# Transposes of the next tile's activations placed later in the last quarter of a gate/up iteration

### What does this kernel compute?

```python
def _act_quant(x):
    scale = 127.0 / jnp.clip(jnp.max(jnp.abs(x), axis=-1, keepdims=True), 1e-05)
    xq = jnp.clip(jnp.round(x * scale), -128.0, 127.0) / scale
    return x + jax.lax.stop_gradient(xq - x)
def _bitlinear(x, w):          # _weight_quant: ternary weights times a scale
    return jnp.einsum('bsi,oi->bso', _act_quant(x), _weight_quant(w))
...
# x: (8, 4096, 1024); inner size 4096
x = x + _L0_attn_ref(_layernorm(x, axis=-1), Wq, Wk, Wv, Wo)   # causal, d_k 128
x = x + _L0_ffn_ref(_layernorm(x, axis=-1), w_gate, w_up, w_down)
# ffn: _bitlinear(silu(_bitlinear(x, w_gate)) * _bitlinear(x, w_up), w_down)
```

### Which lines change?

The transposes of the next tile's `xq2`, with their copy, stand ahead of the sixth of the eight row blocks of q3 (`c == 5`) in place of the third (`c == 2`). A row block has four matmuls, so 20 matmuls of q3 stand ahead of the transposes and 12 behind them, in place of 8 and 24. `emit_ychain` for a tile is called at the head of the following iteration and not at the end of its own, and once more behind the loop for the last tile. Nothing is emitted between those two places.

```diff
@@ -800,6 +800,8 @@
         qpair = [0, 1, 1, 0] if i % 2 == 0 else [1, 0, 0, 1]
         fpair = 0 if i % 2 == 0 else 1
         v_xqt = v_xqt_arr[i]
+        if i >= 1:
+            emit_ychain(i - 1)
 
         for qtr in range(4):
             pr = qpair[qtr]
@@ -813,7 +815,7 @@
             first = True
             tt = 0
             for c in range(HC):
-                if qtr == 3 and c == 2 and i + 1 < NT:
+                if qtr == 3 and c == 5 and i + 1 < NT:
                     emit_Ablock(i + 1)
                 for half in range(2):
                     o0 = qtr * 1024 + half * 512
@@ -880,7 +882,7 @@
                 ds_nq[i - 1] = ('DSN', v2)
             if qtr == 1 and i + 1 < NT:
                 chain_blk2(i + 1)
-        emit_ychain(i)
+    emit_ychain(NT - 1)
 
     tw2 = [('S', s_nqh_t[NT - 1]), ('S', pair_free[0][0]), ('V', pair_free[0][1])]
     tt2 = 0
```

### What does the profiler show before the change?

How to read it: one execution, slowest core, us unless ns; L and a number is a source line. 1 busy time by engine, 2 the same in 40 slices (tenths; PEclk the granted TensorE clock), 3 DMA queues, 4 the chain that set the end, 5 groups by cost and what they waited for, 6 DMA issues and landing times.

```text
span 2622.4 us, 25616 instructions; the slowest of 8 cores (2607.0 to 2622.4 us)
## 1 busy us (share of the span) xinstructions
PE 1722.2 (66%) x9618; PEld 890.6 (34%) x9618; DVE 945.8 (36%) x1433; ACT 808.4 (31%) x797; POOL 76.6 (3%) x200
## 2 busy tenths in 40 slices
PE   1333332122212278888888888888888858999999
PEld 1222231122200134333433433433343323444444
DVE  2333335611147544444434444444444420111011
ACT  2333336644422224333334324433332430000000
POOL 1111100000001000000000000000000000000000
PEclk9655555566655599999989999999999978999999
DMA  5666557633358501011011011101101045444453
GB/s 145 193 188 192 193 198 260 221 105 99 99 168 276 175 33 49 25 48 49 33 40 49 32 41 49 49 25 48 49 33 41 33 142 162 160 143 147 160 160 113
DMA packets 74602, 290.08 MB, mean 111 GB/s; under 512 B 10864, under 2 KB 12912, under 8 KB 62192
## 3 DMA queue, kind: packets, MB, share of 16 engines
q1 hardware_dynamic: 42416, 177.29, 22.5%
q10 hardware_dynamic: 19584, 76.55, 7.3%
q0 software_dynamic: 12480, 34.61, 4.3%
HBM read 212.93 MB, written 76.55 MB: 110 GB/s over the span
## 4 chain that ended last, share of the span: by engine, by line
PE 44%; DVE 21%; ACT 11%; issue 10%; DMA 9%; DVEq 3%; POOL 2%; ACTq 0%; POOLq 0%; SPq 0%
PE pb L951 17%; PE pb L820 10%; PE pb L827 10%; DVE h_sb L839 6%; DMA wdqh<-wdq_st 5%; DVE st_cols L844 4%; ACT kres L837 4%; DVE h_sb L766 2%; ACT nqh_sb L284 2%; ACT wdq_st L420 1%; ACT qres L742 1%; DMA x_st<-x 1%; PE pb L504 1%; PE pb L786 1%; PE pb L306 1%
## 5 line engine op out<-in xcount | busy, mean ns | idle before, releaser
L820 PE MATMUL pb<-wgq,qres 128*128 128x512 bf16 x2048 | 809.3, 395 | 24.3 <-DVE h_sb L839 23.1
L827 PE MATMUL pb<-wuq,qres 128*128 128x512 bf16 x2048 | 806.4, 394 | 0.0
L951 PE MATMUL pb<-wdq_sb,nqt_in 128*128 128x512 bf16 x2048 | 444.0, 380 | 24.5 <-DMA nqt_in<-nqh 24.5
L839 DVE SCALAR_TENSOR_TENSOR h_sb<-pb,st_cols,kres 128x1024 f32<-128x1024 f32 x128 | 164.3, 1284 | 574.5 <-ACT kres L837 574.5
L820 PEld LDWEIGHTS pb<-wgq,qres 128*128 128x128 bf16 x2048 | 208.3, 102 | 284.2 <-issue 65.3
L827 PEld LDWEIGHTS pb<-wuq,qres 128*128 128x128 bf16 x2048 | 207.4, 101 | 253.2 <-issue 33.7
L951 PEld LDWEIGHTS pb<-wdq_sb,nqt_in 128*128 128x128 bf16 x2048 | 200.7, 98 | 267.6 <-issue 27.2
L837 ACT ACTIVATE kres<-pb,st_cols 128x1024 f32<-128x1024 f32 x128 | 141.9, 1109 | 410.0 <-PE pb L827 390.1
L504 PE MATMUL pb<-qres,kres 128*128 128x128 bf16 x528 | 52.1, 258 | 238.1 <-ACT pt L522 223.8
L769 ACT ACTIVATE nqh_sb<-h_sb,konst 128x4096 bf16<-128x4096 f32 x32 | 118.7, 3708 | 215.9 <-DVE h_sb L766 215.9
L961 DVE SCALAR_TENSOR_TENSOR out_sb<-pb,c_all,x_in 128x512 f32<-128x512 f32 x32 | 24.0, 751 | 432.7 <-PE pb L951 432.7
(11 more groups left out here) (155 smaller groups left out, 1522.5 us busy)
## 6 DMA issues: line engine op xcount, KB each, us to landing
nqh<-nqt_sb ACTq DMA_DIRECT2D x32, 1024.0 KB, 3.9
nqt_in<-nqh SPq DMA_DIRECT2D x32, 1024.0 KB, 6.9
x_st<-x POOLq DMA_DIRECT2D x38, 512.0 KB, 6.5
x_st<-x1h SPq DMA_DIRECT2D x32, 512.0 KB, 3.9
x_in<-x1h SPq DMA_DIRECT2D x32, 512.0 KB, 7.8
y<-out_sb ACTq DMA_DIRECT2D x32, 512.0 KB, 7.9
wstage<-x POOLq DMA_DIRECT2D x26, 512.0 KB, 6.3
nqh_sb<-wdt SPq DMA_DIRECT2D x19, 512.0 KB, 5.7
```

What stands on the lines that cost most here:

```text
L820: tt = sc.op('t', (lambda c=c, o0=o0, gb=gb, half=half, par=par: (lambda e: e.matmul(gb[:, half * 512:(half + 1) * 512], xqTb[par][:, c * ...
L827: tt = sc.op('t', (lambda c=c, o0=o0, ub=ub, half=half, par=par: (lambda e: e.matmul(ub[:, half * 512:(half + 1) * 512], xqTb[par][:, c * ...
L839: v_stt_q[(i, qtr)] = sc.op('v', (lambda qtr=qtr, ub=ub, i=i: (lambda e: e.scalar_tensor_tensor(h_sb[:, qtr * 1024:(qtr + 1) * 1024], ub, ...
L951: tt = sc.op('t', (lambda c=c, half=half, par=par: (lambda e: e.matmul(dps[par][:, half * 512:(half + 1) * 512], nqt_in[par][:, c * 128:(c ...
```

### What were the times without the change?

| | before |
|---|---|
| time, median of 3 | 2626.14 us (2625.69 to 2627.58) |
| profiled execution, its own time | 2623.91 us |
| span of the slowest core | 2622.4 us (cores 2607.0 to 2622.4) |
| mean granted TensorE clock, core 0 | 0.822 |
| PE / VectorE / ScalarE busy | 1722.2 / 945.8 / 808.4 us |
| L820 and L827, gate and up matmuls | 809.3 + 806.4 us busy, x2048 each |
| L786, transposes of `xq2` | 32.4 us busy, x256; 181.2 us idle ahead of them |
| L766 / L769, requantization | 77.2 us VectorE / 118.7 us ScalarE |

### Did it help?

Faster: a run takes 5.1% less time than it did.

| | before | after |
|---|---|---|
| time, median of 8 | 2625.74 us | 2490.45 us |
| ratio after / before | | 0.9488 (95% interval 0.9476 to 0.95) |
| span of the slowest core | 2622.4 us | 2488.2 us |
| PE busy, L786 | 32.4 us | 21.9 us |
| idle ahead of L786 | 181.2 us | 100.7 us |

The kernel became 135.3 us faster. The last row is worked out from the launches of the ScalarE instruction that writes `xq2`, one a tile. These two lines are the view of source line L742 in the window from 1000 to 2400 us, before and after; the numbers are the durations (ns) and the first and last start. (2093.5 - 1015.2) / 28 = 38.51 us, and (1965.1 - 1009.4) / 28 = 34.13 us.

What follows compares the result with a forecast made beforehand. Bound: one loop of waits, 38.42 us per gate/up tile. Path 2.6 us, with kept clock 4.6 us; at two thirds kept, 31 x 3.9 = 120 us gave 2505 us, range 2475 to 2560 us.

Steps and rivals of the forecast that it cites:

- The path term: At the wait for xq in gate/up: twelve matmuls moved ahead shrink it from 5.2 to 2.6 us, saving 2.6 us per tile.
- The stretch from q3's Silu to the next q2: In the gate/up loop of waits: 16.64 us through requantization and q0, q1 epilogues, with TensorE's q0 and q1 matmuls mostly hidden.
- The clock term: At transposes and q3 matmuls: the shorter wait mostly keeps 2.4 GHz, making a tile 4.6 us shorter, against 2.6 by path.
- The 3.4 us: From the transposes' start to q3's end at kept clock: 3.4 us in place of 8.0, transposes 0.5 and matmuls 2.6.
- how often the clock is kept: Over the 31 gate/up iterations: clock kept in two thirds, 3.9 us each, 120 us; always kept 143 us, never 74 us.
- what a fall costs: In a gate/up tile whose clock still falls: 2.4 us of the 4.6 us gain remain.
- The way to slower that I had named: Clock still drops, stays 1.2 GHz through next q0 and half of q1: 3 us a tile, about 2720 us; slower 0.03.
- The moved requantization: Requantization call moved to the next iteration's head: changes nothing, VectorE and ScalarE get the same instructions in the same order.

### Why was the prediction right?

**The main cause.** A tile is one iteration of the gate/up loop: four quarters, q0 to q3, of 32 matmuls. Its loop of waits runs through the rounding of the next tile's activations into `xq2`, their transposes and the q3 matmuls behind these. The change let twelve more q3 matmuls run while TensorE waits for `xq2`. That gave two things. The path lost those matmuls: with the wait filled by unused matmuls in both placements, so that the clock stayed at 2.4 GHz in both, the late placement takes 2.60 us less a tile (36.47 to 33.87 us), and 84.8 us less in all. And the clock mostly stopped falling: with the transposes at the old place and 20 unused matmuls ahead of them, the kernel took 2564.53 us beside 2628.22 us, 2.04 us less a tile. The changed kernel keeps 0.26 us a tile of that cost (34.13 against 33.87 us). So 2.60 + 2.04 - 0.26 = 4.38 us a tile, and 31 tiles make the 135 us that were measured, 2625.74 to 2490.45 us. The three terms are differences of four measured tiles and must add up. What supports them is that two were known another way: twelve matmuls at their pitch are 12 x 0.2157 = 2.59 us, and in the traced tile before the change 4.26 us of work ran at 1.2 GHz, half of which is 2.1 us.

**The path term, right.** I had said that the wait for `xq2` ends at the same time whatever stands ahead of it, that the wait shrinks from 5.2 to 2.6 us, and that 12 x 0.215 = 2.6 us leave the path. The trace shows waits of 5.03 and 2.44 us, the same 6.60 us from the q2 Silu to the transposes, and 2.60 us. The stretch from q3's Silu to the next q2, which I had read as bound by the requantization and the two epilogues (Silu and product of q0 and q1) and not by matmuls, kept its length.

**The clock term, right in kind and in size for a tile that keeps the clock.** I had expected such a tile to be 4.6 us shorter, 2.0 us of it by the clock; with the wait filled at the new place it is 4.64 us (38.51 to 33.87 us), and filling the old wait alone gave 2.04 us. The 3.4 us that I had put down from the start of the transposes to the q3 Silu are 0.3 us more than the two parts I gave, 0.5 and 2.6 us; it measured 3.29 us. The filled wait also shows that it is idleness ahead of the transposes that costs, not the number of matmuls: more work in the same place made the kernel 64 us faster. The Trainium skill says the same in "TensorE: Matmul & The Clock Gate", section "What's actually happening": "the default state is throttled, and activity releases the throttle"; the trace agrees, with 0.50 granted in the second half of the 5.03 us wait and 1.00 once it was filled.

**The mis-sized terms: how often the clock is kept, and what a fall costs.** I had put the share at two thirds of the tiles, which made 3.9 us a tile and 2505 us. No row stood behind it, since the waits before were all about 5 us long: it was a guess, and that it lay near is in part luck. The clock was kept in 25 of 30 tiles of the profiled core. For a tile that falls I had left 2.4 of the 4.6 us, so a cost of 2.2 us; it cost about 1.5 us, because only 3.0 us of work lay in the low stretch. Together they make 4.38 us a tile and 2490 us. The waits of 2.44 us lie between two cases: with one row block (four matmuls) more ahead of the transposes (wait 1.58 us) no tile fell and the kernel took 2458.91 us, with one less (wait 3.30 us) 29 of 30 fell on the slowest core and it took 2592.78 us.

**The way to slower that I had named.** The clock was to stay at 1.2 GHz through the next q0 and half of q1. It did not: in the traced tile that fell, the clock was back 3 us after the transposes began. But a mild form of it is real: with the transposes one row block earlier, 5.6 us of work ran at 1.2 GHz in place of 4.3 us, and the clock cost 2.8 us a tile in place of 2.1.

**The moved requantization, right as far as the code shows.** Nothing is emitted between its old and its new place, so it changes no instruction's order on any engine; it was not run alone.

### What carries over to other kernels?

Where an engine waits in its own order for a chain on other engines, put as much ready work ahead of the wait as leaves the later consumer hidden. As long as some of the wait is left, each matmul moved is worth its pitch, here 0.2157 us a tile, and a measured step of four gave 0.86 us. On TensorE price the wait twice, once for its length and once for the work behind it that runs at 1.2 GHz, at half of the low time that falls on work; filling the wait with matmuls that nobody reads measures the second price by itself. Such a price is not a straight line in the length of the wait: from 1.58 over 2.44 to 3.30 us the clock fell in none, a sixth and nearly all of the tiles of the slowest core. So look at the granted clock on every core, since the slowest sets the time: with the wait of 3.30 us the cores fell in 22 to 30 of 30 tiles.

### What did the hardware show that I had not expected?

- A wait of the same length, 2.44 us, came with a fall of the clock in 5 of 30 tiles and without one in the other 25. The tiles that fell came five or six apart on the profiled core. With 3.30 us one core kept the clock in 8 of 30 tiles, another in none. The length of the wait alone does not decide it, and what does stays open.
- In the traced tile with a wait of 3.30 us the clock stayed low for 6.8 us, 5.6 us of it behind the wait. In the changed kernel one tile's low stretch lasted 3.4 us, from 1145.8 to 1149.2, 3.0 us of it behind the wait; half of that is the 1.5 us that the tile is longer.
- The eight transposes run at either clock, as the other matmuls do: 1.01 us at 0.50 granted, 0.61 us at 1.00.
